# Mixing stage without the shared part; shared part on TensorE while VectorE chooses, orders and tabulates; its results scatter-added

## What was changed

The mixing stage keeps its tiles and logits but only the first four hidden products of the shared part, in tiles 8 to 11. The choice of experts moves into the routing stage, where VectorE does it together with ordering and tabulating. TensorE does the other 12 hidden products and all 16 products out of the hidden layer there, in a written order between the routing products. The residual rows are written to DRAM by the mixing stage as they are; ScalarE scales each product of the shared part, and GpSimd scatter-adds it to those rows with an indirect DMA. The bias is added to x on GpSimd, scaled ahead, the product with Wout gets a second PSUM bank, and the mixing loops are unrolled. The turned xn of all tiles, the shared weights and the hidden layer live in the experts' weight slots. The routing stage has two buffers of one-hot tiles in place of three.

```diff
+MS = SHARED // P
+HT, WS1, XT = 0, 1, 3
+HIDDEN = {8: 0, 9: 1, 10: 2, 11: 3}
...
+def hidden(pe, share, at, h_ps, w_hi, w_lo):
+
+    b, m = at // MS, at % MS
+    wait(pe, share["relu_done"], at - 1)
+    ws, tokens = slice(m * P, (m + 1) * P), slice(b * SEQ, (b + 1) * SEQ)
+    for k in range(KD):
+        ws1_hi, ws1_lo = (w[:, WS1, k * SHARED:(k + 1) * SHARED][:, ws] for w in (w_hi, w_lo))
+        xT_hi, xT_lo = (w[:, XT + k, tokens] for w in (w_hi, w_lo))
+        pe.matmul(h_ps[m % 2][:], ws1_hi, xT_lo, start=(k == 0), stop=False)
+        pe.matmul(h_ps[m % 2][:], ws1_lo, xT_hi, start=False, stop=False)
+        last = pe.matmul(h_ps[m % 2][:], ws1_hi, xT_hi, start=False, stop=(k == KD - 1))
+    last.then_inc(share["h_done"], 1)
+
+
+def hidden_relu(act, share, at, h_ps, relu):
+
+    act.wait_ge(share["h_done"], at + 1)
+    wait(act, share["square_done"], at - 1)
+    act.activation(relu[at % 2][:], h_ps[at % 2][:], ACT.Relu).then_inc(share["relu_done"], 1)
+
+
+def hidden_square(pool, share, at, relu, squared):
+
+    pool.wait_ge(share["relu_done"], at + 1)
+    wait(pool, share["h_low"], at - 1)
+    pool.tensor_tensor(squared[at % 2][:], relu[at % 2][:], relu[at % 2][:], ALU.mult).then_inc(share["square_done"], 1)
+
+
+def hidden_high(act, share, at, squared, w_hi):
+
+    b, m = at // MS, at % MS
+    act.wait_ge(share["square_done"], at + 1)
+    wait(act, share["s_done"], TILES * b)
+    act.copy(w_hi[:, HT, m * SEQ:(m + 1) * SEQ], squared[at % 2][:]).then_inc(share["h_high"], 1)
+
+
+def hidden_low(dve, share, at, squared, w_hi, w_lo):
+
+    m = at % MS
+    dve.wait_ge(share["h_high"], at + 1)
+    dve.tensor_tensor(w_lo[:, HT, m * SEQ:(m + 1) * SEQ], squared[at % 2][:], f32(w_hi[:, HT, m * SEQ:(m + 1) * SEQ]), ALU.subtract) \
+        .then_inc(share["h_low"], 1)
...
-        x1 = sb("m_rows", [P, NT, DIM])
         zeros, one = sb("m_zeros", [P, DIM]), sb("m_one", [P, 1])
-        wout_raw, *raw = (x1[:, b * TILES:(b + 1) * TILES, :] for b in range(1, BATCH))
-        wr_raw = x1[0:EXPERTS, TILES - 1, :]
+        raw = [sb(f"m_raw{i}", [P, MS, DIM]) for i in range(2)]
+        wout_raw, wr_raw = hidden_rows, sb("m_wr_raw", [EXPERTS, DIM])
...
+                    sp.wait_ge(s["x1_done"], t + 1)
+                    sp.dma_start(sums_scr[0][t * P:(t + 1) * P, :], x1[i][:]).then_inc(x1_out[i], 16)
...
+                def add_bias(t):
+                    i = t % 2
+                    pool.wait_ge(x_in[i], 16 * (t // 2 + 1))
+                    wait(pool, s["x1_done"], t - 1)
+                    pool.tensor_tensor(x_bias[i][:], x_in_sb[i][:], bias_rows[:], ALU.add).then_inc(s["x_biased"], 1)
+
+                pool.wait_ge(s["bias_done"], 1)
+                for t in range(2):
+                    add_bias(t)
+                for t in range(NT):
+                    pool.wait_ge(s["y_done"], t + 1)
+                    pool.dma_start(sums_scr[1][t * P:(t + 1) * P, :], zeros[:]).then_inc(s["rows_cleared"], 16)
+                    if t + 2 < NT:
+                        add_bias(t + 2)
+                    if t in HIDDEN:
+                        hidden_square(pool, share, HIDDEN[t], relu, squared)
...
-                    dve.tensor_tensor(y_bias[:], y_ps[:], bout_rows[:], ALU.add).then_inc(s["y_biased"], 1)
-                    dve.wait_ge(s["y_biased"], t + 1)
-                    dve.wait_ge(x_in[i], 16 * (u + 1))
-                    dve.scalar_tensor_tensor(row, y_bias[:], tanh_x[:], x_in_sb[i][:], ALU.mult, ALU.add).then_inc(s["x1_done"], 1)
-                    if earlier:
+                    dve.wait_ge(s["x_biased"], t + 1)
+                    wait(dve, x1_out[i], 16 * (t // 2))
+                    dve.scalar_tensor_tensor(x1[i][:], y_ps[i][:], tanh_x[:], x_bias[i][:], ALU.mult, ALU.add).then_inc(s["x1_done"], 1)
...
+                    if t - 2 in HIDDEN:
+                        hidden_low(dve, share, HIDDEN[t - 2], squared, w_hi, w_lo)
...
-                        if before and c == 3:
-                            for j in range(TILES):
-                                at = TILES * (b - 1) + j
-                                dve.wait_ge(s["s_done"], at + 1)
-                                row = x1[:, bass.ds(at, 1), :].rearrange("p o d -> p (o d)")
-                                dve.scalar_tensor_tensor(row, s_ps[j % 2][:], tanh_ffn[:], row, ALU.mult, ALU.add).then_inc(s["s_added"], 1)
...
+                def logits(b):
+                    tokens = slice(b * SEQ, (b + 1) * SEQ)
+                    pe.wait_ge(s["x_low"], TILES * (b + 1))
+                    wait(pe, s["logits_kept"], b)
+                    for k in range(KD):
+                        xT_hi, xT_lo = (w[:, XT + k, tokens] for w in (w_hi, w_lo))
+                        pe.matmul(l_ps[:], wr_lo[:, k, :], xT_lo, start=(k == 0), stop=False)
+                        pe.matmul(l_ps[:], wr_lo[:, k, :], xT_hi, start=False, stop=False)
+                        pe.matmul(l_ps[:], wr_hi[:, k, :], xT_lo, start=False, stop=False)
+                        last = pe.matmul(l_ps[:], wr_hi[:, k, :], xT_hi, start=False, stop=(k == KD - 1))
+                    last.then_inc(s["logits_done"], 1)
+
+                def turn_logits(b):
+                    pe.wait_ge(s["logits_T_kept"], b + 1)
+                    for j in range(TILES):
+                        last = pe.transpose(l_ps[:, j * P:(j + 1) * P], logits_T[:, j * P:(j + 1) * P], ident[:])
+                    last.then_inc(s["logits_turned"], 1)
 
                 pe.wait_ge(s["w_low"], 2 * KD + 1)
-                turn_a_tile(0, 0)
+                turn_a_tile(0)
                 pe.wait_ge(s["wout_steps"], 2)
-                batches(pe, batch)
...
+                for t in range(NT):
+                    i = t % 2
+                    pe.wait_ge(s["a_low"], t + 1)
+                    if t + 1 < NT:
+                        turn_a_tile(t + 1)
+                    wait(pe, s["x1_done"], t - 1)
+                    for k in range(KD):
+                        ks = slice(k * P, (k + 1) * P)
+                        pe.matmul(y_ps[i][:], aT_lo[i][:, ks], wout_hi[:, k, :], start=(k == 0), stop=False)
+                        pe.matmul(y_ps[i][:], aT_hi[i][:, ks], wout_lo[:, k, :], start=False, stop=False)
+                        last = pe.matmul(y_ps[i][:], aT_hi[i][:, ks], wout_hi[:, k, :], start=False, stop=(k == KD - 1))
+                    last.then_inc(s["y_done"], 1)
+                    if t > 0:
+                        turn_x_tile(t - 1)
+                    if t % TILES == 1 and t > TILES:
+                        turn_logits(t // TILES - 1)
+                    if t in HIDDEN:
+                        hidden(pe, share, HIDDEN[t], h_ps, w_hi, w_lo)
+                    if t % TILES == 0 and t > 0:
+                        logits(t // TILES - 1)
+                turn_x_tile(NT - 1)
+                logits(BATCH - 1)
+                turn_logits(BATCH - 1)
...
+                sp.wait_ge(gates_done, 1)
+                sp.dma_start(xn_scr[:, :, DIM:].rearrange("t p e -> p t e"), weight[:]).then_inc(gates_out, 16)
...
+                def add_rows(at):
+                    pool.wait_ge(share["s_kept"], at + 1)
+                    pool.indirect_dma_start(out=sums_scr[0], out_offset=bass.IndirectOffsetOnAxis(ap=rows_i[:, at:at + 1], axis=0),
+                                            in_=s_sb[at % 2][:], in_offset=None, compute_op=ALU.add).then_inc(s_out[at % 2], 16)
+
+                square(4)
+                square(5)
                 for i in range(GATHERS):
                     pool.memset(f32(xg[i][:]), 0.0).then_inc(xg_cleared, 1)
+                for at in range(0, 4):
+                    add_rows(at)
...
+                square(14)
+                square(15)
+                for at in range(12, 16):
+                    add_rows(at)
+                for i in range(2):
+                    pool.wait_ge(s_out[i], 16 * NT // 2)
+                pool.wait_ge(gates_out, 16)
                 pool.wait_ge(xg_cleared, GATHERS)
...
+                def keep_s(at):
+                    act.wait_ge(share["s_done"], at + 1)
+                    wait(act, s_out[at % 2], 16 * (at // 2))
+                    act.activation(s_sb[at % 2][:], s_ps[at % 2][:], ACT.Copy, scale=tanh_ffn[:]).then_inc(share["s_kept"], 1)
+
+                positive(4)
+                positive(5)
+                for at in range(0, 4):
+                    keep_s(at)
+                high(4)
+                high(5)
+                positive(6)
+                positive(7)
...
+                def first(at):
+                    hidden(pe, share, at, h_ps, w_hi, w_lo)
+
+                def second(at):
+                    tokens = slice(at % TILES * P, (at % TILES + 1) * P)
+                    pe.wait_ge(share["h_low"], MS * (at // TILES + 1))
+                    wait(pe, share["s_kept"], at - 1)
+                    for m in range(MS):
```

(221 more changed lines are left out.)

386 lines of the change are left out of this document (114 added, 272 removed).

## What the kernel has to compute

```python
x = x + tanh(g_xattn) * (attention(layernorm(x), ctx) @ Wout + bout)
xn = layernorm(x)
# the mixture of experts, on xn
s = sigmoid(xn @ Wr.T + br)                    # 2048 tokens x 32 experts
group_w = top_k(s.reshape(T, 8, 4), 2)[0].sum(-1)
masked = s inside the best 4 groups, else 0
idx = top_k(masked, 6)[1]
w = s[idx] / (s[idx].sum(-1) + 1e-20) * 2.5
moe = sum over the chosen experts e of w_e * square(relu(xn @ W1[e].T)) @ W2[e].T
shared = square(relu(xn @ Ws1.T)) @ Ws2.T
x = x + tanh(g_ffn) * (shared + moe)
```

## Baseline

| what | value |
|---|---|
| time, median of 3 runs | 1446.39 us (1443.81 to 1447.42) |
| profiled execution, its own time | 1447.24 us |
| span of its trace | 1445.6 us |
| TensorE busy | 1255.9 us, 87% of the span |
| VectorE busy | 958.5 us, 66% |
| ScalarE busy | 715.2 us, 49% |
| GpSimd busy | 545.2 us, 38% |
| DMA mean rate | 176 GB/s |

### One profiled run, no edit

One profiled execution on the slowest core, in us unless ns is written; L12 is line 12 of the kernel. 1 busy time (PEld: TensorE's weight loads), 2 busy tenths in 40 slices (PEclk: granted clock), 3 DMA queues, 4 the chain that ended last, 5 costly groups with the idle time before them and its releaser, 6 DMA issues. The chain is left out here.

```text
span 1445.6 us, 27109 instructions
## 1 busy us (share of the span) xinstructions
PE 1255.9 (87%) x7424; PEld 879.0 (61%) x7425; DVE 958.5 (66%) x1870; ACT 715.2 (49%) x1282; POOL 545.2 (38%) x468
## 2 busy tenths in 40 slices
PE   4999799999999999977899952389999999999960
PEld 3787344444444444425777740278888888888860
DVE  5875567777777777725655566956766777676633
ACT  3332167777777777762212210055555565565520
POOL 1333212212222122202111111057777777787750
PEclk9999569999999999997999985589999999999985
DMA  5777859888989898725333211088899989879519
GB/s 196 199 202 208 215 147 237 205 219 215 238 209 219 219 233 207 182 91 189 117 127 121 81 30 62 26 226 194 202 205 200 202 202 212 169 189 197 92 20 348
DMA packets 190989, 254.85 MB, mean 176 GB/s; under 512 B 45720, under 2 KB 113304, under 8 KB 186816
## 3 DMA queue, kind: packets, MB, share of 16 engines
q1 hardware_dynamic: 155936, 184.70, 46.7%
q0 software_dynamic: 32672, 65.08, 21.4%
q10 hardware_dynamic: 2304, 4.20, 0.8%
HBM read 160.79 MB, written 109.84 MB: 187 GB/s over the span
## 5 line engine op out<-in xcount | busy, mean ns | idle before, releaser
L674 DVE TENSOR_REDUCE a_tops<-a_top_ps 128x1 f32<-128x512 f32 x512 | 329.6, 686 | 129.5 <-PE a_top_ps L735 129.5
L628 ACT ACTIVATE a_probs<-a_logit_ps 128x1024 f32<-128x1024 f32 x256 | 257.6, 1024 | 71.9 <-PE a_logit_ps L745 70.7
L1553 POOL DMA_INDIRECT sums_scr<-e_y,row_token x128 | 208.0, 1625 | 67.3 <-issue 28.1
L735 PE MATMUL a_top_ps<-k_op,q_op 48*128 48x512 f32 x512 | 188.1, 523 | 3.1 <-DVE a_tops L674 3.1
L598 POOL TENSOR_TENSOR a_less_hi<-a_minus,a_one 4x512 fp32r<-4x512 f32 x32 | 33.0, 1032 | 360.6 <-ACT a_minus L634 360.6
L1630 PE MATMUL e_h_ps<-w_hi,e_xT_lo 128*128 x512 | 148.7, 290 | 3.7 <-DVE e_xT_lo L1593 2.2
L735 PEld LDWEIGHTS a_top_ps<-k_op,q_op 48*128 48x128 f32 x512 | 79.5, 192 | 118.5 <-DVE a_tops L674 79.4
L1549 POOL DMA_INDIRECT xg<-xn_scr,row_token x120 | 132.8, 1107 | 44.6 <-issue 28.5
L1632 PE MATMUL e_h_ps<-w_lo,e_xT_hi 128*128 x512 | 145.5, 284 | 0.0
L1631 PE MATMUL e_h_ps<-w_hi,e_xT_hi 128*128 x512 | 145.4, 284 | 0.0
L1606 DVE TENSOR_SCALAR e_y<-e_y_ps,xg 128x512 f32<-128x512 f32 x128 | 96.1, 751 | 70.4 <-issue 58.2
(11 more groups left out here) (307 smaller groups left out, 2470.1 us busy)
## 6 DMA issues: line engine op xcount, KB each, us to landing
wt_scr<-a_w_turned SPq DMA_DIRECT2D x32, 1024.0 KB, 4.2
w_raw<-wt_scr SPq DMA_DIRECT2D x128, 256.0 KB, 4.7
w_raw<-in_L_ffn_W SPq DMA_DIRECT2D x32, 512.0 KB, 4.6
a_w_raw<-in_L_ffn_W SPq DMA_DIRECT2D x32, 512.0 KB, 4.7
q_op<-qT_scr SPq DMA_DIRECT2D x192, 64.0 KB, 4.4
k_op<-kT_scr SPq DMA_DIRECT2D x192, 64.0 KB, 4.6
sums_scr<-m_zeros POOLq DMA_DIRECT2D x18, 256.0 KB, 2.3
p_x<-in_x SPq DMA_DIRECT2D x4, 1024.0 KB, 12.1
```

The costliest lines, as they stand in the source:

```text
L628: act.activation(probs[s % 2][:, 2 * slot:2 * slot + 2, :].rearrange("p j q -> p (j q)"), logit_ps[slot][:], ACT.Exp, scale=1.0 / math.sqr ...
L674: dve.reduce_max(tops[i][:, head, c:c + 1], top_ps[odd][:], AX.X).then_inc(top_found, 1)
L735: pe.matmul(top_ps[odd][:], q_op[i][rows, pair, c * P:(c + 1) * P], k_op[i][rows, pair, :], start=True, stop=True).then_inc(top_scored, 1)
L1553: pool.indirect_dma_start(out=sums_scr[b % 2], out_offset=bass.IndirectOffsetOnAxis(ap=row_token[:, b:b + 1], axis=0), in_=y[b % DEEP][:], ...
```

## Measured

Change in run time: -3.2%.

The changed kernel takes 1399.53 us (median, 1396.68 to 1400.41) against 1446.51 us of the kernel before beside it: a ratio of 0.9679, 95% interval 0.9662 to 0.9697. That is 47 us less. The spans are 1445.6 and 1398.1 us.

The account below looks back on a forecast made before the run. Routing was taken as VectorE-bound with TensorE mostly idle; starting 99 us earlier but lasting 108 us, it would bring the first gather 53 us earlier, trimmed to 50 us for engines waiting in turn: 1397 us, between 1378 and 1421.

Parts of the forecast that it names:

- What bounds routing: Routing stage of the kernel before: VectorE is the bound, busy 29.11 of 30 us, TensorE busy 8.67 us at half clock.
- The start of routing: End of the new mixing stage: routing starts near 775 us of the trace, 99 us earlier than before.
- The 15 steps from tile to tile: New mixing stage after its first product: 15 more tiles at 4.9 us, 74 us.
- the logits and four hidden products: New mixing stage: three batches of logits and four hidden products add about 13 us.
- Tail and barrier: End of the new mixing stage, before routing starts: 15 us.
- The 4.9 us of a tile: Mixing: time per tile without shared work, read from four tiles of the kernel before between 672.65 and 692.07.
- The length of routing: New routing stage, from its start to the first gather: 108 us.
- stalls: New routing stage: fixed order, with scatter-adds holding back ScalarE's two buffers, costs 15 to 20 us more.
- the 62 us: New routing stage: VectorE's old routing work, counted as 62 us.
- The choice: Choice of experts on VectorE, moved into the routing stage: about 20 us.
- the shared part, put at 8: New routing stage: VectorE's low parts for the shared products, 8 us.
- The way to the other side: Routing stage at half clock: 28 products take 154 us, first gather near 940, about 1450 us in all; slower had 0.03.

## Looking back

### Why the prediction was right, and where its reasons were off

**The main cause.** The gain is overlap: 12 of the 16 products into the hidden layer and all 16 out of it run on TensorE while VectorE chooses, orders and tabulates. With the same kernel but the two made to take turns, the routing stage went from 108.3 to 161.0 us and the kernel from 1399.5 to 1456.5 us (one run), slower than the 1445.3 us of the kernel before measured beside it. Leaving the shared part out altogether shortened the kernel before by 67 us (1445.3 to 1378.1) and the changed one by 31 us (1399.5 to 1368.1). So some 36 of the 47 us come from where the shared part runs, and some 10 from the rewritten mixing stage; each of the times without the shared part is known to about 5 us. The 36 us hold all that the change did to the shared part, the scaling on ScalarE and the scatter-add in place of VectorE's addition too; of these only the overlap was undone by itself.

**What bounds routing: right.** The prediction read routing as bound by VectorE, with TensorE at half clock and mostly idle, so that products moved there would cost little. The routing stage of the changed kernel with the shared part left out took 83.3 us, VectorE busy for 76.7 of them and TensorE for 18.7 at a granted clock of 0.52. The shared part made it only 25 us longer although its products there are 28 x 2.72 = 76 us of TensorE.

**The start of routing: near.** Forecast near 775 us of the trace, measured 779.37. The 15 steps from tile to tile were put at 74 us and the logits and four hidden products at 13 more, 87 in all; they took 91.1. Tail and barrier were put at 15 us and took 779.37 - 764.17 = 15.2. Two errors partly cancel in this sum. The 4.9 us of a tile had been read from the first batch of the old kernel; the first four steps of the new one took (691.33 - 673.04) / 4 = 4.6 us, which makes 69 us of 15 steps where 74 were put. The rest, put at 13 us, took 22.5. The step from the fifth tile to the sixth alone took 701.99 - 691.33 = 10.7 us, and the other two at which a batch ends 9.1 and 9.3: TensorE waits there for the low part of the batch's last tile (1.4 us in the first), does the logits of the batch, and only then multiplies and turns the next tile.

**The length of routing: right sum, in part by luck, with one wrong reason.** VectorE's work was put at 62 + 20 + 8 = 90 us and was 88.0 us busy; stalls were put at 15 to 20 us and were 17.7; the stage was put at 108 us and took 108.3. But the 62 us was the length of the old stage, in which VectorE was busy for 55.3. The choice, put at 20 us, added 76.7 - 55.3 = 21.4, and the shared part, put at 8, added 88.0 - 76.7 = 11.3: the low parts took 8.3 us, and building the one-hot tiles ran 3.0 us longer (345 ns against 309 ns for each of 96 operations; the cause was not isolated). What was put too high and too low nearly cancelled. The prediction also blamed the stalls in part on the scatter-adds and ScalarE's two buffers. With four buffers, ScalarE's 18.5 us of waiting for scatter-adds vanished and the stage became only 0.8 us shorter. The waits that remain point at the written order on TensorE: VectorE waits 4.2 us until the small product that spreads the experts' leads has its turn behind four products out of the hidden layer, and 5.3 us for the table products, each behind a product of 2.7 us, with two buffers of one-hot tiles. With the shared part left out the first wait is 0.3 us and the second is gone. Whether another order, or the third buffer of one-hot tiles that the change gave up, would win them back was not run.

**The way to the other side: did not happen.** A routing stage at half clock would have made the products 154 us. With the products in it, TensorE's granted clock was 0.91 on average; with the products done first and the rest after them, it was 0.96 and then 0.55, where VectorE was the busy engine.

**What the prediction did not see.** It gave no term to the rewritten mixing stage. Without the shared part the changed kernel is 10 us faster than the kernel before (1368.1 against 1378.1 us). In the traces the 15 steps from tile to tile took 87.1 us in place of 98.3, and 9.6 of these 11.2 us lie in the three steps at which a batch of four tiles ends. With the bias addition back on VectorE the whole changed kernel's mixing stage took 6.3 us more, again nearly all of it in those three steps. But traces with an unaltered mixing stage also differ there, by up to 3.8 us in the 15 steps, together with the granted clock (1.00 in one, 0.74 in another, in the first such step). So the bias addition is worth something between 3 and 8 us, and what the second PSUM bank, the unrolled loops and the clock bring of the rest was not isolated.

### What to carry to other kernels

When a stage is bound by one engine and the next by another, compare their busy times in windows: the independent products of the first can fill the second at the price of its stalls, here 25 us of stage for 76 us of TensorE. Before blaming a wait that an engine shows, ask whether its end moves the bound engine: taking away 18.5 us of ScalarE's waits shortened the stage by 0.8 us, and VectorE's own waits stayed at some 18 us. Before a few us are put down to an edit, compare traces of code that was not edited: the same mixing tiles took 91.1, 92.9 and 94.9 us in three of them. Work moved off the bound engine has to be counted on the engine that gets it, and on what the two share.

### What the runs showed of the hardware

GpSimd's addition on x holds up a VectorE operation that runs beside it. Timelines of GpSimd and of VectorE in the kernel after:

```profile
684.52 1.28 POOL L953 TENSOR_TENSOR m_x_bias<-m_x,m_bias 128x512 f32<-128x512 f32 x1 [1.74 <-DMA m_x<-in_x]
```

```profile
684.76 1.06 DVE L1054 SCALAR_TENSOR_TENSOR m_square<-m_rough,m_var_eps 128x1 f32<-128x1 f32 x1
...
695.98 0.22 DVE L1054 SCALAR_TENSOR_TENSOR m_square<-m_rough,m_var_eps 128x1 f32<-128x1 f32 x1
```

The operation on one element per partition takes 0.22 us alone and 1.06 us here; it ends at 685.82, when GpSimd's addition ends at 685.80. It is so beside GpSimd's work in four of the 16 tiles of this trace, with 1.02 to 1.13 us, and each time the two end within 0.02 us of each other; in the other twelve it takes 0.22 us. The Trainium skill's page "SBUF — State Buffer", section "Who interferes with whom", says that a VectorE instruction with two inputs in SBUF contends with a GpSimd instruction that reads SBUF, and that the port pair the two share is an exclusive lock. The trace agrees: this operation reads SBUF twice, and it shows a wait to the end of the other, 0.84 us, and not a slower run. Such waits did not take back all of the gain: VectorE's busy time in the tiles fell by 5.0 us where 10.3 us of additions left it.

TensorE's granted clock went with its work. In the routing stage with the products done first and VectorE's work after them, the granted clock was 0.96 over the 81.1 us in which TensorE was busy for 77.8, and 0.55 over the 79.9 us in which it was busy for 20.4; with both together it was 0.91.

A scatter-add of 128 rows takes 1.58 us of GpSimd (median of 16), and from issue to landing 4.6 to 8.0 us, 4.8 in the middle:

```profile
engine op xcount: duration ns min/median/max, first and last start us, forms
L1273 POOL DMA_INDIRECT sums_scr<-r_s_sb,r_rows_i x16: 1549/1583/2242, 791.3 to 872.2; - x16
...
DMA to landing us min/median/max: 4.6/4.8/8.0
```
